# A decoder layer's tail in finer pieces: softmax denominators in token order, output projection per head, norms and int8 rounding by halves and partly on ScalarE

## What was changed

Nine things change, all behind the cross-attention loop. (1) The denominators come from 16 matmuls with `p_sum` as the stationary operand and one column of ones as the moving one, so they land as 128 tokens by 16 values in one bank. (2) VectorE takes a 128x16 reciprocal in place of two 128x512 ones; the cross-attention output is copied to `xo` by ScalarE, unscaled. (3) The output projection is made per head, 16 matmuls with 64 rows each, into four banks; VectorE scales head 0 and adds the residual, ScalarE scales head 1, and VectorE adds the two. (4) Statistics, variance and inverse square root go by halves of four tiles. (5) ScalarE normalises the second half, VectorE the first. (6) Maximum, rounding, transposes and copies of the quantised rows go by halves, and the first `gate_and_up` stands between the transposes of the halves. (7) In the feed-forward block the multiply-and-add-MAGIC step moves to ScalarE (`hidden_round`), and VectorE subtracts MAGIC (`hidden_int(p - 1)`) one pair later, behind the maximum of pair p; `residual(p - 2)` and its row statistics follow. (8) `hidden_transpose`, the copy out and `down` signal per tile. (9) At the end the first four tiles are normalised and stored before the last residual, and the last four are shared by VectorE and ScalarE. ScalarE also runs one small SiLU ahead of the tail. `norm_rows`, `row_stats` and TensorE's last loop stay as they are.

```diff
-            for n in range(1, 3):
-                pool.wait_ge(var_ready, n + 1)
-                for half in HALVES:
-                    inv_sqrt(rstd[:, half], var_eps[:, half]).then_inc(rstd_ready, 1)
+            for n, half in enumerate(HALVES + HALVES):
+                pool.wait_ge(var_ready, n + 2)
+                inv_sqrt(rstd[:, half], var_eps[:, half]).then_inc(rstd_ready, 1)
...
-            act.wait_ge(x_intT_ps, 1)
-            for part in (slice(0, 2 * P), slice(2 * P, S)):
-                act.activation(x_intT[:, part], ps[:, 0, :].bitcast(BF16)[:, part], ACT.Copy).then_inc(x_intT_ready, 1)
+            act.activation(act_gate[:, 0, 0:1], x_bias[:, :], ACT.Silu)
+            act.wait_ge(x_den, 1)
+            for c in range(2):
+                act.activation(xo[:, c * 512:(c + 1) * 512], ps[:, OB + c, :], ACT.Copy).then_inc(xo_ready, 1)
+            act.wait_ge(x_rec_ready, 1)
+            for c, half in enumerate(HALVES):
+                act.wait_ge(y_ready, 3 + c)
+                for i in range(NT)[half]:
+                    ins = act.activation(lhat[:, i, :], ps[:, 2 + c, i % 4 * E:(i % 4 + 1) * E], ACT.Copy, scale=x_rec[:, XH * i + 1:XH * i + 2])
+                ins.then_inc(y_scaled, 1)
+            def norm_half(dst, half):
+                for i in range(NT)[half]:
+                    ins = act.activation(dst[:, i, :], z[:, i, :], ACT.Identity, bias=neg_mean[:, i:i + 1], scale=rstd[:, i:i + 1])
+                return ins
+            act.wait_ge(last_mean, 1)
+            norm_half(x2, HALVES[1]).then_inc(x2_ready, 1)
+            for n in range(2):
+                act.wait_ge(x_intT_ps, n + 1)
+                act.activation(x_intT[:, n * 512:(n + 1) * 512], ps[:, n, :].bitcast(BF16)[:, 0:512], ACT.Copy).then_inc(x_intT_ready, 1)
             def silu(p):
                 act.wait_ge(gu_ready, p + 1)
+                act.wait_ge(scale_ready, p // 2 + 1)
                 if p >= 2:
                     act.wait_ge(h_ready, p - 1)
@@ -952,21 +980,34 @@
                     ins = act.activation(act_gate[:, p % 2, j * F:(j + 1) * F], ps[:, 2 + j, :], ACT.Silu, scale=gate_scale[:, i:i + 1])
                 ins.then_inc(silu_ready, 1)
+            def hidden_round(p):
+                act.wait_ge(hid_q_ready, p + 1)
+                if p >= 1:
+                    act.wait_ge(h_int_ready, 2 * p)
+                for j in range(2):
+                    i = 2 * p + j
+                    act.activation(hid_rnd[:, j * F:(j + 1) * F], hid[:, p % 2, j * F:(j + 1) * F], ACT.Identity,
+                                   bias=magic[:, 0:1], scale=hid_q[:, i:i + 1]).then_inc(hid_rnd_ready, 1)
             def hidden_out(p):
-                act.wait_ge(h_intT_ps, p + 1)
-                if p >= 1:
-                    act.wait_ge(down_ready, p)
                 for j in range(2):
-                    ins = act.activation(hid_intT[:, j, :], ps[:, 6 + j, 0:F // 2].bitcast(BF16), ACT.Copy)
-                ins.then_inc(h_intT_ready, 1)
+                    act.wait_ge(h_intT_ps, 2 * p + j + 1)
+                    if p >= 1:
+                        act.wait_ge(down_ready, 2 * p + j - 1)
+                    act.activation(hid_intT[:, j, :], ps[:, 6 + j, 0:F // 2].bitcast(BF16), ACT.Copy).then_inc(h_intT_ready, 1)
             silu(0)
             for p in range(NT // 2):
                 if p + 1 < NT // 2:
                     silu(p + 1)
+                hidden_round(p)
                 hidden_out(p)
+            act.wait_ge(last_mean, 2)
+            norm_half(out_sb, slice(NT - 2, NT)).then_inc(out_ready, 1)
...
+            def half_moments(half, first=None):
+                for i in range(half.start if first is None else first, half.stop):
+                    ins = dve.bn_aggr(moments[:, i, :], stats[:, i, :])
+                link(ins)
+                dve.tensor_scalar(var_eps[:, half], moments[:, half, 1], LN_EPS, None, ALU.add).then_inc(var_ready, 1)
...
-            for c in range(2):
-                half = slice(c * 512, (c + 1) * 512)
-                dve.wait_ge(x_den, c + 1)
-                link(dve.reciprocal(x_den_rec[:, half], ps[:, 6 + c, :]))
-                dve.tensor_tensor(xo[:, half], ps[:, OB + c, :], x_den_rec[:, half], ALU.mult).then_inc(xo_ready, 1)
+            dve.wait_ge(x_den, 2)
+            dve.reciprocal(x_rec[:, :], ps[:, 6, 0:NT * XH]).then_inc(x_rec_ready, 1)
+            dve.wait_ge(x_rec_ready, 1)
             dve.wait_ge(x_biased, 2)
-            residual_stats(0, x1b, 3)
-            row_moments()
+            for c, half in enumerate(HALVES):
+                dve.wait_ge(y_ready, 3 + c)
+                for i in range(NT)[half]:
+                    ins = dve.scalar_tensor_tensor(z[:, i, :], ps[:, c, i % 4 * E:(i % 4 + 1) * E], x_rec[:, XH * i:XH * i + 1], x1b[:, i, :], ALU.mult, ALU.add)
+                link(ins)
+                dve.wait_ge(y_scaled, c + 1)
+                link(dve.tensor_tensor(z[:, half, :], z[:, half, :], lhat[:, half, :], ALU.add))
+                link(row_stats(z, half.start, half.stop))
+                half_moments(half)
+            norm_rows(x2, HALVES[0], 3).then_inc(x2_ready, 1)
+            dve.wait_ge(rstd_ready, 4)
+            dve.scalar_tensor_tensor(neg_mean[:, HALVES[1]], moments[:, HALVES[1], 0], -1.0, rstd[:, HALVES[1]], ALU.mult, ALU.mult).then_inc(last_mean, 1)
             for n, half in enumerate(HALVES):
-                ins = norm_rows(x2, half, 3 + n)
-            link(ins)
-            link(dve.tensor_reduce(row_max[:, :], x2[:, :, :], AX.X, ALU.max, apply_absolute_value=True))
-            link(dve.tensor_scalar(row_dq[:, :], row_max[:, :], 1e-5, 1.0 / 127.0, ALU.max, ALU.mult))
-            link(dve.reciprocal(row_q[:, :], row_dq[:, :]))
-            for i in range(NT):
-                ins = dve.tensor_scalar(x_rnd[:, i, :], x2[:, i, :], row_q[:, i:i + 1], MAGIC, ALU.mult, ALU.add)
-            link(ins)
-            dve.tensor_scalar(x_int[:, :, :], x_rnd[:, :, :], MAGIC, 127.0, ALU.subtract, ALU.min).then_inc(x_int_ready, 1)
-            dve.tensor_scalar(gate_scale[:, :], row_dq[:, :], w_unit[:, 0:1], None, ALU.mult).then_inc(x_int_ready, 1)
-            link(dve.tensor_scalar(row_scale[:, :], row_dq[:, :], w_unit[:, 1:2], None, ALU.mult))
+                dve.wait_ge(x2_ready, n + 1)
+                link(dve.tensor_reduce(row_max[:, half], x2[:, half, :], AX.X, ALU.max, apply_absolute_value=True))
+                link(dve.tensor_scalar(row_dq[:, half], row_max[:, half], 1e-5, 1.0 / 127.0, ALU.max, ALU.mult))
+                link(dve.reciprocal(row_q[:, half], row_dq[:, half]))
+                for i in range(NT)[half]:
+                    ins = dve.tensor_scalar(x_rnd[:, i, :], x2[:, i, :], row_q[:, i:i + 1], MAGIC, ALU.mult, ALU.add)
+                link(ins)
+                dve.tensor_scalar(x_int[:, half, :], x_rnd[:, half, :], MAGIC, 127.0, ALU.subtract, ALU.min).then_inc(x_int_ready, 1)
+                dve.tensor_scalar(gate_scale[:, half], row_dq[:, half], w_unit[:, 0:1], None, ALU.mult).then_inc(scale_ready, 1)
+                link(dve.tensor_scalar(row_scale[:, half], row_dq[:, half], w_unit[:, 1:2], None, ALU.mult))
             def residual(p):
-                dve.wait_ge(down_ready, p + 1)
                 for j in range(2):
                     i = 2 * p + j
-                    ins = dve.scalar_tensor_tensor(z[:, i, :], ps[:, j, 0:E], hid_dq[:, i:i + 1], x2[:, i, :], ALU.mult, ALU.add)
-                ins.then_inc(down_used, 1)
+                    dve.wait_ge(down_ready, i + 1)
+                    dve.scalar_tensor_tensor(z[:, i, :], ps[:, j, 0:E], hid_dq[:, i:i + 1], x2[:, i, :], ALU.mult, ALU.add).then_inc(down_used, 1)
+                dve.wait_ge(down_used, 2 * p + 2)
+                return row_stats(z, 2 * p, 2 * p + 2)
+            def hidden_int(p):
+                if p >= 2:
+                    dve.wait_ge(h_intT_ps, 2 * p - 2)
+                for j in range(2):
+                    dve.wait_ge(hid_rnd_ready, 2 * p + j + 1)
+                    dve.tensor_scalar(hid_int[:, p % 2, j * F:(j + 1) * F], hid_rnd[:, j * F:(j + 1) * F], MAGIC, 127.0, ALU.subtract, ALU.min).then_inc(h_int_ready, 1)
+                two = slice(2 * p, 2 * p + 2)
+                link(dve.tensor_scalar(hid_dq[:, two], hid_dq[:, two], w_unit[:, 2:3], None, ALU.mult))
             for p in range(NT // 2):
                 up = psf[:, 4 * 512:6 * 512]
@@ -1367,29 +1434,22 @@
                 link(dve.tensor_tensor(hid_max[:, two], hid_max[:, two], row_scale[:, two], ALU.mult))
                 link(dve.tensor_scalar(hid_dq[:, two], hid_max[:, two], 1e-5, 1.0 / 127.0, ALU.max, ALU.mult))
                 link(dve.reciprocal(hid_q[:, two], hid_dq[:, two]))
-                link(dve.tensor_tensor(hid_q[:, two], hid_q[:, two], row_scale[:, two], ALU.mult))
+                dve.tensor_tensor(hid_q[:, two], hid_q[:, two], row_scale[:, two], ALU.mult).then_inc(hid_q_ready, 1)
                 if p >= 1:
```

(96 more changed lines are left out.)

## The computation

```python
attn = jax.nn.softmax(attn, axis=-1)                    # 2 heads of width 64
out = jnp.einsum('bhij,bhjd->bhid', attn, v)
x = _layernorm(x + (out.transpose(0, 2, 1, 3).reshape(b, m, INNER) @ Wo.T + bo))

def _act_quant(x):
    scale = 127.0 / jnp.clip(jnp.max(jnp.abs(x), axis=-1, keepdims=True), 1e-05)
    return jnp.clip(jnp.round(x * scale), -128.0, 127.0) / scale
# _bitlinear(x, w) = _act_quant(x) @ ternary(w).T
gate = jax.nn.silu(_bitlinear(x, w_gate))               # 128 -> 512
up = _bitlinear(x, w_up)                                # 128 -> 512
x = _layernorm(x + _bitlinear(gate * up, w_down))       # 512 -> 128
```

## Baseline

| what | before |
|---|---|
| median of three | 569.04 us |
| profiled execution, its own time | 566.19 us |
| its span in the trace | 564.2 us |
| mean granted clock of TensorE | 0.856 of full speed |
| PE busy | 437.4 us |
| DVE (VectorE) busy | 375.5 us |
| ACT (ScalarE) busy | 221.8 us |
| first denominator matmul starts | 504.55 us |
| first SiLU pair starts | 530.23 us |
| product of pair 0, 1, 2, 3 starts | 531.60, 536.69, 542.30, 547.90 us |
| second store of the output is issued | 561.45 us |

### Profiler output for the unedited kernel

One profiled execution on the slowest core, in us unless ns is written; L12 is line 12 of the kernel. 1 busy time (PEld: TensorE's weight loads), 2 busy tenths in 40 slices (PEclk: granted clock), 3 DMA queues, 4 the chain that ended last, 5 costly groups with the idle time before them and its releaser, 6 DMA issues.

```text
span 564.2 us, 10489 instructions
## 1 busy us (share of the span) xinstructions
PE 437.4 (78%) x4199; PEld 224.6 (40%) x4200; DVE 375.5 (67%) x740; ACT 221.8 (39%) x376; POOL 80.5 (14%) x80
## 2 busy tenths in 40 slices
PE   6306873999999999899996999757898888873351
PEld 3202212555555555455554576344333223222131
DVE  3608997788888888787895511055366666658696
ACT  3201101554554555455543466506444433410340
POOL 2412321000200002000020000024100334221001
PEclk9557675999999999999997899967799999885565
DMA  5632331000000000000000000000000000000001
GB/s 161 183 112 77 98 115 79 22 3 2 2 1 2 2 2 1 1 3 2 2 1 1 2 2 2 2 1 0 8 1 3 10 8 7 8 6 1 0 1 37
DMA packets 10696, 13.73 MB, mean 24 GB/s; under 512 B 4604, under 2 KB 8285, under 8 KB 10077
## 3 DMA queue, kind: packets, MB, share of 16 engines
q1 hardware_dynamic: 10653, 13.11, 7.7%
HBM read 10.91 MB, written 2.20 MB: 23 GB/s over the span
## 4 chain that ended last, share of the span: by engine, by line
PE 53%; issue 24%; DVE 13%; POOL 4%; ACT 2%; POOLq 2%; DMA 1%; SPq 0%; DVEq 0%; ACTq 0%
PE ps L1574 11%; PE ps L1538 9%; PE ps L1433 9%; PE ps L1546 7%; DVE half_max L1061 4%; PE ps L1543 3%; PE ps L1652 2%; ACT probs L853 2%; DVE q_rows L1122 1%; PE ps L1632 1%; PE ps L1439 1%; POOL rn_ctx L734 1%; DVE x_den_rec L1328 1%; PE ps L1445 1%; POOLq L811 1%
## 5 line engine op out<-in xcount | busy, mean ns | idle before, releaser
L853 ACT ACTIVATE probs<-ps 128x512 f32<-128x512 f32 x256 | 138.1, 597 | 128.9 <-PE ps L1546 69.6
L1085 DVE TENSOR_REDUCE half_max<-ps 128x1 f32<-128x512 f32 x192 | 120.5, 683 | 21.9 <-PE ps L1433 21.7
L1433 PE MATMUL ps<-k_rows,q_rows 120*128 120x512 bf16 x256 | 92.0, 422 | 7.9 <-DVE half_max L1061 7.3
L1574 PE MATMUL ps<-probs,v_ext 128*32 128x512 f32 (+4 forms) x960 | 71.1, 403 | 1.2 <-ACT probs L853 1.2
L1546 PE MATMUL ps<-q_rows,k_rows 120*128 120x256 bf16 (+6 forms) x368 | 66.4, 282 | 0.0
L1538 PE MATMUL ps<-q_blk,pe_win 128*64 128x64 f32 x1472 | 55.3, 232 | 0.0
L1538 PEld LDWEIGHTS ps<-q_blk,pe_win 128*64 128x64 f32 x1472 | 50.8, 145 | 4.6 <-issue 1.8
L1258 DVE TENSOR_TENSOR p_sum<-p_sum,xp 128x2048 f32<-128x2048 f32 x19 | 43.5, 2290 | 10.6 <-ACT xp L908 10.4
L1068 DVE TENSOR_REDUCE bias_max<-ps 128x2 f32<-128x258 f32 x64 | 26.4, 418 | 27.7 <-PE ps L1439 27.4
L1433 PEld LDWEIGHTS ps<-k_rows,q_rows 120*128 120x128 bf16 x256 | 22.2, 102 | 49.8 <-DVE half_max L1061 18.6
L1546 PEld LDWEIGHTS ps<-q_rows,k_rows 120*128 120x128 bf16 x368 | 30.8, 98 | 25.3 <-ACT probs L853 8.6
(11 more groups left out here) (181 smaller groups left out, 508.9 us busy)
## 6 DMA issues: line engine op xcount, KB each, us to landing
k_rows<-k_parts_d SPq DMA_DIRECT2D x4, 648.6 KB
q_rows<-q_parts_d SPq DMA_DIRECT2D x12, 192.0 KB
k_rows<-in_onehot_dram SPq DMA_DIRECT2D x4, 432.4 KB
k_parts_d<-k_part SPq DMA_DIRECT2D x3, 288.2 KB, 5.2
cx<-in_ctx_dram SPq DMA_DIRECT2D x18, 48.0 KB, 1.8
q_parts_d<-q_part SPq DMA_DIRECT2D x3, 256.0 KB, 5.0
w_ffn<-in_w_ffn_dram SPq DMA_DIRECT2D x1, 768.0 KB, 32.0
xT<-in_xT_dram SPq DMA_DIRECT2D x1, 512.0 KB
```

Of the source, the lines that this page charges most:

```text
L853: act.activation(probs[:, J % 2, c * CHUNK:(c + 1) * CHUNK], ps[:, SCORE_BANKS[n % len(SCORE_BANKS)], :], ACT.Exp).then_inc(scores_used, 1)
L1085: dve.tensor_reduce(half_max[:, u, c:c + 1], src, AX.X, ALU.max).then_inc(side_used, 1)
L1433: return pe.matmul(out, qr(hg, u // NT, u % NT * P, P), kr(hg, u // NT, c * 512, 512), start=True, stop=True)
L1574: mm = pe.matmul(out, v_ext[:, J, g, :], rhs, start=(J == 0 and all(p[1] // 512 != bank for p in pieces[:x])), stop=True, skip_group_check ...
```

## On the chip

New time over old: 1.0066, so slower.

The changed kernel takes 571.43 us (median of seven, 570.07 to 573.54) against 567.99 us for the kernel before, run beside it (median of seven, 565.81 to 569.96): a ratio of 1.0066, 95% interval 1.0039 to 1.0094. It is 3.4 us slower. The profiled execution took 572.56 us, with a span of 570.8 us and a mean granted clock of 0.857.

A forecast was written before the change was run, and what follows sets the result against it. The prediction took the 59.6 us tail to be bound by waits, not any engine's total. Losses of 0.4 + 4.8 + 1.6 = 6.8 us turned 569.0 into 575.8, given as 575.0 us for a better clock; range 569.5 to 579.5.

The forecast's parts named there:

- The loop: Feed-forward loop: the chain from product 1 to product 2 becomes 8.0 us instead of 5.6, twice, so 4.8 us lost.
- The 0.88 us that VectorE saves per pair: Feed-forward loop: VectorE's saving of 0.88 us per pair is not what the next pair waits for.
- The end: Kernel end: last rounding on ScalarE behind pair 2's copy, more linked steps, shorter last norm giving part back; 1.6 us lost.
- The front: First denominator matmul to first product: product put at 532.0 us against 531.6, so 0.4 us lost.
- the head-wise projection: Front: sixteen projection matmuls mean 32 more weight loads; the projection ends near 519, where it ended at 516.8.
- an overlap of the two heads' 64-row loads: Front, way to end not slower: overlapping loads, or 64 loads at twice the clock, return about 7 us, giving 568.5 us.
- faster loads: Front, alternative to overlapping loads: the 64 loads run at twice the clock; about 7 us come back, giving 568.5 us.
- The denominators: Front: sixteen full 128x128 weight blocks are 32 loads, 7.1 to 8.3 us, ending near 511.6.
- What the halved norms win back: Front, projection to first product: halved norms and quantisation recover what the matmuls lose, 1.8 us sooner than before.
- A better clock: Feed-forward loop: a better clock would shorten TensorE's steps, so 575.0 us was given rather than 575.8.
- slower by over 0.5%: Whole kernel: outcome of being more than 0.5% slower, given chance 0.72.

## Afterwards

### Why the direction was forecast rightly and the size too large

**The main cause.** A product is VectorE's multiplication of gate and up for one pair of tiles; the loop's speed is the distance between products. The kernel is 3.4 us slower because the subtraction that finishes the rounding of pair p was put behind the product and the maximum of pair p + 1 on VectorE, while TensorE still issues the transposes of pair p ahead of the gate and up matmuls of pair p + 2. These matmuls started 3.3 us after what they needed was ready, and two of the three distances between products grew by 2.20 and 2.14 us, 4.34 us together. With the whole rounding back on VectorE and ahead of the next product, and all else of the change kept, the tail (first denominator matmul to the end) fell from 63.25 to 58.10 us and the kernel took 566.0 us against 571.43 changed and 568.51 before. With the subtraction deferred and ScalarE free of the rounding the two distances stayed 7.74 and 7.73 us: the deferral alone makes them, without the slower engine. But undoing the deferral alone was no cure: with ScalarE still rounding and VectorE subtracting in the old place, the distances were 6.56, 6.57 and 7.39 us, 20.5 together as against 20.1 in the changed kernel, and the kernel took 572.48 us, since VectorE then waited 2.00 us for ScalarE.

**The loop, forecast as 8.0 us in place of 5.6, twice, 4.8 us lost: right.** Measured were 7.81 and 7.74 us. Each term of the chain was there: the maximum and small steps ended 3.3 us behind the product's start, the subtractions took 0.75 us, gate and up 1.91, SiLU 1.26. The 0.2 us that is over lies in the signals and in overlap: the first subtraction started 3.18 us behind the start of the product, and gate and up 1.31 us behind that.

**"The 0.88 us that VectorE saves per pair is not what the next pair waits for": right.** With this multiply-and-add put back on VectorE and the subtraction still deferred, the three distances were 4.57, 7.74 and 7.73 us, against 4.57, 7.81 and 7.74. What the forecast left out is that the first distance, which has no transposes ahead of it, gets shorter when the rounding as a whole no longer stands ahead of product 1: before, VectorE was busy for 4.82 of its 5.09 us, and it became 4.57 us, 0.52 less. With the whole rounding back in its old place it was 5.03 us.

**The end, 1.6 us lost: right in size, one of its reasons not named.** It is 1.68 us, 17.98 against 16.30. With the multiply-and-add back on VectorE it was 17.41 us, and with the subtraction also back in its old place 16.82. So by these runs 0.57 us come from rounding on ScalarE, 0.59 us from the deferral, which the forecast did not name for this stage, and 0.52 us from the rest, which no run takes apart.

**The front, forecast as 0.4 us lost: this step failed.** From the first denominator matmul to product 0 it gained 1.90 us (27.05 to 25.15). The term that was mis-sized is the head-wise projection: it was put at 7.1 us, from 32 weight loads at the 0.22 us of a full 128x128 block, and took 3.78 us. The prediction had named an overlap of the two heads' 64-row loads as a way to be wrong, priced it together with faster loads at 7 us, and had not put it in the sum; 3.3 us of it came. With four tiles of one head ahead of four of the other the projection took 5.13 us: 1.35 us of the 3.3 missed are the alternation of the two row halves. The other 2.0 us were saved in that order too, in which 12 of 15 neighbouring matmuls use the same half; no run isolates why. The Trainium skill, "TensorE: Matmul & The Clock Gate", section "The mechanism" of Part 3, says that a weight load overlaps matmuls in flight only when it goes to another row group. The trace agrees that another row group is quicker, 0.118 us per pass with alternating halves against 0.160 us mostly without, but not with the "only": the records of the full 128-row loads cover 6.90 of the 6.98 us that their matmuls took. The denominators were sized nearly right, 6.98 us for 7.1 to 8.3: a full block with one column to move took 0.218 us per pass, about what its load took.

**What the halved norms win back, 1.8 us in the forecast of the front: mis-sized too.** The projection was to end 14.45 us behind the first denominator matmul and product 0 to follow 13.0 us later, 1.8 us sooner than before. It ended after 10.69 us (12.23 before), and product 0 followed 14.46 us later (14.82 before), only 0.36 us sooner. VectorE, busy with the first half's residual and statistics until 520.01 us, took up the second half 1.8 us after TensorE had made it. So of the 3.8 us by which the projection ended ahead of the forecast, 2.3 us reached product 0.

**The sum.** Forecast: 0.4 + 4.8 + 1.6 = 6.8 us, given as 575.0. Measured in the trace: -1.90 - 0.52 + 4.34 + 1.68 = 3.60 us. A better clock, for which the forecast took 0.8 us off, played no part: the distance between products 1 and 2 was 7.81 us with a mean granted clock of 0.55 in that stretch, and again 7.81 us with 0.50 (1.2 GHz throughout) in the run that projected four tiles of one head ahead of four of the other. That the kernel is slower is clear of noise; that it is slower by over 0.5%, the outcome given the most chance, is likely but not certain, as the interval is 0.39 to 0.94%.

**Moving work to ScalarE.** The Trainium skill, "Perfetto Trace Analysis", section "Optimizing Scalar/DVE Operations", says that offloading some work to ScalarE may make sense when VectorE is saturated. VectorE was nearly so in this loop (4.82 of 5.09 us), yet no stage of the tail was shorter for it in the runs: the same two roundings took 1.51 us on ScalarE and 0.88 on VectorE, and VectorE needs their result. With the subtraction in its old place VectorE waited 2.00 us for ScalarE and the first two distances were 6.6 us, where they were 5.03 us with the whole rounding on VectorE; with the subtraction deferred they were the same on either engine but for 0.07 us.

### What to carry to other kernels

Before a step is deferred behind the next iteration's work, look at which instruction of another engine waits for it, and what stands behind that instruction in the same queue: here late transposes held up matmuls that had been ready for 3.3 us, and VectorE's lighter load turned into idle time. Before a step is moved to another engine, look at who needs its result and how soon: here VectorE itself did, and rounding on ScalarE with the subtraction in its old place gained nothing either. Judge each part of a large change by its own stage, since this one held a gain of 1.9 us and a loss of 4.3, and the gain could be kept. For float32 blocks of 64 rows, put the two row halves side by side in program order (3.78 us against 5.13 here).

### What the runs showed of the hardware that was not expected

- At a granted clock of 0.50 a float32 pass with a 128x128 stationary block and a single moving column took 0.218 us (32 in 6.98 us), and one with 128 moving columns 0.26 us (eight in 2.08 us). A pass with 64x128 blocks and 128 moving columns took 0.118 us with the row halves alternating and 0.160 us with 12 of 15 neighbouring matmuls in the same half.
- ScalarE multiplied and added a constant over two float32 128x512 tiles in 1.51 us, VectorE in 0.88 us; four 128x128 tiles were normalised in 1.65 us and 1.10 us.
- The 128x16 reciprocal took 0.26 us, the two 128x512 ones 3.35 us each.
